# Routing the last tile from its residual, with fp32r one-hot products and transposed gathers

**Profile.** One profiled execution on the slowest core, in us unless ns is written; L12 is line 12 of the kernel. 1 busy time (PEld: TensorE's weight loads), 2 busy tenths in 40 slices (PEclk: granted clock), 3 DMA queues, 4 the chain that ended last, 5 costly groups with the idle time before them and its releaser, 6 DMA issues.

```text
span 753.2 us, 12302 instructions
## 1 busy us (share of the span) xinstructions
PE 733.2 (97%) x4760; PEld 554.5 (74%) x4760; DVE 435.3 (58%) x980; ACT 310.1 (41%) x520; POOL 156.3 (21%) x162
## 2 busy tenths in 40 slices
PE   7899999999999999999999999999999999999996
PEld 5444354545455454578999999999999998888885
DVE  5423456666666663768975455555555565565631
ACT  2122212121212121355555556555565665656631
POOL 2132130505050401123510301310211211120201
PEclk9999999999999999999999999999999999999999
DMA  9999999999999999940645635745665656674602
GB/s 312 402 418 418 396 403 414 407 413 404 418 402 419 401 420 400 371 152 30 208 151 195 168 122 193 199 166 198 174 222 167 214 184 209 234 207 175 175 2 29
DMA packets 36477, 199.40 MB, mean 265 GB/s; under 512 B 4716, under 2 KB 5372, under 8 KB 15680
## 3 DMA queue, kind: packets, MB, share of 16 engines
q1 hardware_dynamic: 29912, 186.74, 64.5%
q0 software_dynamic: 4704, 9.14, 6.4%
q10 hardware_dynamic: 1800, 2.70, 1.1%
HBM read 188.19 MB, written 10.37 MB: 264 GB/s over the span
## 4 chain that ended last, share of the span: by engine, by line
PE 85%; DMA 7%; DVE 3%; SPq 2%; issue 1%; ACT 1%; POOL 0%; POOLq 0%
PE ps L854 11%; PE ps L813 9%; PE ps L1078 8%; PE ps L1080 8%; PE ps L1079 8%; PE ps L1100 4%; PE ps L1101 4%; PE ps L1102 4%; PE ps L1109 4%; PE ps L1110 4%; PE ps L1111 4%; PE ps L869 3%; DMA arena<-in_w_qkv 3%; DMA arena<-in_ctx 3%; PE ps L781 2%; PE ps L788 1%
## 5 line engine op out<-in xcount | busy, mean ns | idle before, releaser
L485 POOL TENSOR_TENSOR small<-small 128x1 f32<-128x1 f32 x64 | 24.4, 381 | 547.8 <-DVE yb_space L1709 196.2
L1080 PE MATMUL ps<-xT,low_a 128*128 128x288 f32 (+5 forms) x384 | 110.2, 287 | 0.0
L1291 ACT ACTIVATE hid<-ps 128x288 f32<-128x288 f32 (+5 forms) x128 | 50.6, 395 | 141.8 <-PE ps L1080 139.4
L1678 DVE TENSOR_TENSOR h_ring<-hid,h_ring 128x288 fp32r<-128x288 f32 (+5 forms) x128 | 55.6, 435 | 83.6 <-ACT h_ring L1296 83.6
L854 PE MATMUL ps<-arena 128*64 128x512 f32 (+1 forms) x416 | 95.4, 599 | 1.6 <-DMA arena<-in_ctx 0.8
L1530 DVE TENSOR_TENSOR low_a<-w_raw_a,high_b 128x2048 fp32r<-128x2048 f32 x32 | 73.3, 2291 | 37.8 <-ACT high_b L1218 37.8
L813 PE MATMUL ps<-arena 128*64 128x512 f32 x384 | 85.9, 596 | 1.1 <-DMA arena<-in_ctx_turned 0.8
L1158 ACT COPY arena<-ps 128x512 f32<-128x512 f32 (+2 forms) x90 | 42.0, 526 | 100.7 <-PE ps L788 62.8
L1078 PE MATMUL ps<-xT,high_b 128*128 128x288 f32 (+5 forms) x256 | 74.9, 293 | 0.0
L1079 PE MATMUL ps<-xT,high_b 128*128 128x288 f32 (+5 forms) x256 | 73.4, 287 | 0.0
L1080 PEld LDWEIGHTS ps<-xT,low_a 128*128 128x128 f32 x384 | 72.5, 189 | 0.0
(11 more groups left out here) (219 smaller groups left out, 1629.9 us busy)
## 6 DMA issues: line engine op xcount, KB each, us to landing
arena<-in_ctx_turned SPq DMA_DIRECT2D x48, 1024.0 KB, 22.8
arena<-in_ctx SPq DMA_DIRECT2D x48, 1024.0 KB, 18.9
w_raw_a<-in_w SPq DMA_DIRECT2D x48, 1024.0 KB, 4.9
w_raw_b<-in_w SPq DMA_DIRECT2D x16, 1024.0 KB, 4.8
arena<-in_mask SPq DMA_DIRECT2D x8, 800.5 KB, 21.4
tokens_x<-arena SPq DMA_DIRECT2D x11, 256.0 KB, 13.1
arena<-in_w_qkv SPq DMA_DIRECT2D x8, 256.0 KB, 4.7
out<-res SPq DMA_DIRECT2D x8, 256.0 KB, 9.2
```

The lines of the kernel that those rows point to most:

```text
L1080: mm = pe.matmul(o, w_low[2 * f][:, cols], high[:, k, 0:w.width], start=False, stop=(k == KC - 1))
L1291: nc.scalar.activation(hid[:, c % 2, 0:w.width], bank(c % UP_BANKS)[:, 0:w.width], ACT.Gelu).then_inc(gelu_done, 1)
L1678: dve.tensor_tensor(h_ring[:, c % RING, 1, 0:w.width], hid[:, c % 2, 0:w.width], h_ring[:, c % RING, 0, 0:w.width].bitcast(F32), ALU.subtr ...
```

**Timings so far.**

| | before |
|---|---|
| median of 3 runs | 754.7 us (754.33 to 756.3) |
| the profiled execution's own time | 754.9 us |
| its span in the profile | 753.2 us |
| TensorE (PE) busy | 733.2 us, 97% |
| VectorE (DVE) busy | 435.3 us, 58% |
| ScalarE (ACT) busy | 310.1 us, 41% |
| TensorE busy from 340 to 350 us | 9.21 of 10 us |
| DMA share from 340 to 350 us | 0.15 |
| DMA share from 60 to 300 us | 1.01 |
| granted TensorE clock, mean | 0.998 of full speed |

**Task.**

```python
x = x + _L0_xattn_ref(_layernorm(x), ctx_1024, ctx_1024, mask, gamma, beta)
x = x + _L0_attn_ref(_layernorm(x), W_qkv, W_out)
x = x + _L0_ffn_ref(_layernorm(x), router_w, expert_w1, expert_w2)

def _L0_ffn_ref(x, router_w, expert_w1, expert_w2):
    scores = xf @ router_w.T
    top_v, top_i = jax.lax.top_k(scores, 2)
    routing_w = jax.nn.softmax(top_v, axis=-1)
    for e in range(8):
        w_e = jnp.sum(jnp.where(top_i == e, routing_w, 0.0), axis=-1)
        h = jax.nn.gelu(xf @ expert_w1[e].T, approximate=False)
        out = out + h @ expert_w2[e].T * w_e[:, None]
```

**Patch.** For the last tile alone, the transposes and the router work on the residual rows (`tile_of(LAST)`) instead of the normalized ones. The router's weights are centred for it (each expert's mean over the 512 inputs is subtracted, formed by a product with ones in the setup), and the factor 1/deviation enters where the two gates' ratio is formed. The normalization itself stays and is written later, and its rows are split into a high and a low part for two fp32r one-hot products per chunk in place of one fp32 product. Gathered rows reach PSUM by transposes in place of products with the identity. Around this, the previous tile's transposes, router and ranks, the ratios, the gates and the position sums are placed elsewhere in the engines' lists.

```diff
@@ setup, TensorE and VectorE
+            router_sums()
+            dve.scalar_tensor_tensor(out=router_centred, scalar=-1.0 / D, in1=rw_sb, op0=ALU.mult, op1=ALU.add,
+                                     in0=bank(bank_at("centre", 0))[:, 0:EXPERTS].unsqueeze(1).to_broadcast([P, KC, EXPERTS])
+                                     ).then_inc(copied[False], 1)
@@ TensorE
+            def router_sums():
+                pe.wait_ge(rw_in, 16)
+                o = open_fill("centre", 0)
+                for k in range(KC):
+                    mm = pe.matmul(o[:, 0:EXPERTS], ones, rw_sb[:, k, :], start=(k == 0), stop=(k == KC - 1))
+                mm.then_inc(filled, 1)
             def turn_second(t):
-                pe.wait_ge(xn2_ready, t + 1)
-                turn_rows("xr", t, xr[t % 2])
+                if t == LAST:
+                    wait_copied(pe, "out", LAST)
+                    turn_rows("xr", LAST, tile_of(LAST))
+                else:
+                    pe.wait_ge(xn2_ready, t + 1)
+                    turn_rows("xr", t, xr[t % 2])
@@ first_rows
-                                  start=(t == 0), stop=False)
+                                  start=(t == 0), stop=False, is_transpose=True)
@@ hot_rows
-                    mm = pe.matmul(bank(k)[:, 0:WIDTHS[0]], xr[t % 2][:, k * P:(k + 1) * P], hot[t % 2],
-                                   start=False, stop=(t == LAST))
-                    if t == LAST:
-                        mm.then_inc(x_turned, 1)
+                    o = bank(k)[:, 0:WIDTHS[0]]
+                    if t < LAST:
+                        pe.matmul(o, xr[t % 2][:, k * P:(k + 1) * P], hot, start=False, stop=False)
+                    else:
+                        pe.matmul(o, xn_parts[:, 0, k, :], hot_last, start=False, stop=False)
+                        if k == 0:
+                            pe.wait_ge(xn_split, TILES + 1)
+                        pe.matmul(o, xn_parts[:, 1, k, :], hot_last, start=False, stop=True).then_inc(x_turned, 1)
@@ TensorE, order
             own_scores(LAST)
+            turn_second(LAST - 1)
             values(LAST, range(1, KC - 1))
             turn_own_probs(LAST)
             values(LAST, range(KC - 1, KC))
-            turn_second(LAST - 1)
+            router(LAST - 1)
             weigh(LAST)
-            router(LAST - 1)
-            first_rows()
+            first_rows(range(2))
+            ranks(LAST - 1)
             turn_second(LAST)
-            keep_busy(4, open_fill("rank", LAST - 1))
-            ranks(LAST - 1)
+            first_rows(range(2, len(STATIC[0].tiles)))
             router(LAST)
             hot_rows(LAST - 1, range(KC - 1))
+            keep_busy(8, open_fill("rank", LAST))
             ranks(LAST)
@@ ScalarE
+            copy_fill("xr", LAST - 1, xrT, shown=by_chunk)
             copy_fill("u", LAST, uu)
-            copy_fill("xr", LAST - 1, xrT, shown=by_chunk)
...
+            act.wait_ge(xn2_ready, TILES)
+            act.wait_ge(filled, filled_at("u", LAST))
+            act.copy(xn_parts[:, 0, :, :], by_chunk(xr[LAST % 2])).then_inc(xn_high, 1)
@@ VectorE
+            def low_rows():
+                dve.wait_ge(xn_high, TILES + 1)
+                dve.tensor_tensor(xn_parts[:, 1, :, :], xr[LAST % 2].rearrange("p (k t) -> p k t", k=KC),
+                                  xn_parts[:, 0, :, :].bitcast(F32), ALU.subtract).then_inc(xn_split, 1)
@@ VectorE, order
+            second_sum(LAST - 1)
             second_norm(LAST - 1)
             tops(LAST)
...
             copy_pt(LAST)
-            second_norm(LAST)
             route_first(LAST - 1)
-            route_ratio(LAST - 1)
+            second_sum(LAST)
             hot_places(LAST - 1)
             route_rank(LAST - 1)
+            second_norm(LAST)
             route_first(LAST)
-            route_ratio(LAST)
+            low_rows()
+            route_ratio(LAST - 1)
             hot_places(LAST)
             route_rank(LAST)
-            route_second(LAST - 1)
-            route_second(LAST)
+            route_ratio(LAST)
             for k in range(KC):
...
+            route_second(LAST - 1)
+            route_second(LAST)
             dve.wait_ge(count_done, 1)
             own.then_next(dve.tensor_copy(count, bank(6)[:, 0:EXPERTS]))
-            gates(LAST - 1)
-            gates(LAST)
             split_low(STATIC[0], 1)
...
                     low_h(w, c)
+                    if w.kind == 0 and c == 0:
+                        gates(LAST - 1)
+                        gates(LAST)
                     if w.kind == 0 and c in FIRST_SPLITS:
                         split_low(w, FIRST_SPLITS[c])
-                    if w.kind == 0 and c == 2:
+                    if w.kind == 0 and c == 3:
                         count_order()
-FIRST_SPLITS = {0: 2, 1: 3, 3: 4, 4: 5, 6: 6, 7: 7}
+FIRST_SPLITS = {1: 2, 2: 3, 4: 4, 5: 5, 6: 6, 7: 7}
```

More of the change, by code:

```diff
@@ L42 @@
 RING = 4
-COUNT_AT = (5, 9, 13)
-FIRST_SPLITS = {0: 2, 1: 3, 3: 4, 4: 5, 6: 6, 7: 7}
+COUNT_AT = (9, 11, 13)
+FIRST_SPLITS = {1: 2, 2: 3, 4: 4, 5: 5, 6: 6, 7: 7}
 UP_BANKS = 3
@@ L70 @@
 LAST = TILES - 1
+LATE_VALUES = ("u", LAST)
 def fill_order():
@@ L86, in fill_order @@
         yield "vo", 0, n
+    yield "centre", 0, 0
     for r in range(1, TILES):
@@ L98, in fill_order @@
                     ("u", LAST - 1), ("pt", LAST - 1), ("xn", LAST), ("out", LAST - 1), ("g", LAST),
-                    ("s", LAST), ("pt", LAST), ("u", LAST), ("xr", LAST - 1), ("out", LAST),
-                    ("logit", LAST - 1), ("xr", LAST), ("rank", LAST - 1), ("logit", LAST), ("rank", LAST)):
+                    ("s", LAST), ("xr", LAST - 1), ("pt", LAST), ("u", LAST), ("logit", LAST - 1), ("out", LAST),
+                    ("rank", LAST - 1), ("xr", LAST), ("logit", LAST), ("rank", LAST)):
         yield kind, t, 0
@@ L110, in by_act @@
         return t == LAST - 1
-    return n % 2 == 0 if kind in ("wq", "wk", "m") else kind not in ("vo", "out", "qr", "logit", "rank")
+    return n % 2 == 0 if kind in ("wq", "wk", "m") else kind not in ("vo", "centre", "out", "qr", "logit", "rank")
 ACTS = [by_act(kind, t, n) for kind, t, n in FILLS]
@@ L129, in bank_at @@
         return n
+    if (kind, t) == LATE_VALUES:
+        return NBLK - 2
     return NBLK + FILL[kind, t, n] % BANKS
@@ L253, in build @@
         own_space = sb("own_space", [P, 2 * P + KC * EXPERTS])
+        router_centred = sb("router_centred", [P, KC, EXPERTS])[:]
         row_no = sb("row_no", [P, PLACES], I32)[:]
@@ L268, in build @@
             pass
+        with (nc.sbuf_tensor("before_hot", [P, 42632 + WIDTHS[0]], F32), nc.sbuf_tensor("hot_last", [P, WIDTHS[0]], F32R) as hot_row):
+            hot_last = hot_row[:]
         high_c = sb("high_c", [P, 2, WBLK], F32R)
@@ L337, in build @@
         rest = [view(42632 + i * 2 * D, 2, D) for i in range(RESTS)]
-        hot = [arena[:, 42632 + i * WIDTHS[0]:42632 + (i + 1) * WIDTHS[0]] for i in range(2)]
+        hot = arena[:, 42632:42632 + WIDTHS[0]]
         zeros = arena[:, 43400:43400 + D]
@@ L751, in open_fill @@
             def open_fill(kind, t, n=0):
-                if (prev := bank_before(kind, t, n)) is not None:
+                if (kind, t) == LATE_VALUES:
+                    pe.wait_ge(masked, 2 * TILES)
+                elif (prev := bank_before(kind, t, n)) is not None:
                     act, count = prev
@@ L902, in weigh @@
                 pe.matmul(o, prT, uu, start=True, stop=True).then_inc(filled, 1)
-            def turn_second(t):
-                pe.wait_ge(xn2_ready, t + 1)
-                turn_rows("xr", t, xr[t % 2])
+            def router_sums():
[4 more added lines that the diff above has]
+                mm.then_inc(filled, 1)
+            def turn_second(t):
+                if t == LAST:
[4 more added lines that the diff above has]
+                    turn_rows("xr", t, xr[t % 2])
             def router(t):
                 wait_copied(pe, "xr", t)
-                if t == 0:
-                    pe.wait_ge(rw_in, 16)
+                if t == LAST:
+                    wait_copied(pe, "centre", 0)
+                weights = router_centred if t == LAST else rw_sb
                 o = open_fill("logit", t)
                 for k in range(KC):
-                    mm = pe.matmul(o[:, 0:EXPERTS], xrT[:, k, :], rw_sb[:, k, :], start=(k == 0), stop=(k == KC - 1))
+                    mm = pe.matmul(o[:, 0:EXPERTS], xrT[:, k, :], weights[:, k, :], start=(k == 0), stop=(k == KC - 1))
                 mm.then_inc(filled, 1)
@@ L922, in ranks, with first_rows @@
                 pe.matmul(o, before_me, both[par], start=False, stop=True).then_inc(filled, 1)
-            def first_rows():
+            def first_rows(tiles):
                 pe.wait_ge(masked, 2 * TILES)
                 pe.wait_ge(att_read, TILES)
+                wait_copied(pe, "u", LAST)
                 w = STATIC[0]
-                for t, (a, m) in enumerate(w.tiles):
+                for t in tiles:
```

(23 more changed lines are left out.)

**Estimate beforehand.** Between last attention tile and first expert, some 15 us, a dependent chain sets the time, TensorE waiting for VectorE. Terms: 1.0 - 0.3 + 0.3 + 0.4 - 0.4 = 1.0 us gained, hence 753.7 us, range 751.9 to 755.4.

**After the run.** New time over old: 0.9965, so close to no change.

The changed kernel takes 752.8 us (median of 13 executions, 750.58 to 754.52), the kernel before, timed beside it, 755.25 us (13 executions, 753.81 to 756.33). The ratio is 0.9965, 95% interval 0.9954 to 0.9975: 2.45 us by the medians.

What follows compares the result with a forecast made beforehand.

Steps and rivals of the forecast that it cites:

- The norm off the chain: Last tile, between residual sum and transposes: 3.0 us norm leaves the chain, ends near 343.0; last routing 1.0 us earlier.
- Low part and previous ratio: VectorE's low part of the normalized rows and previous tile's ratio precede the last one-hot matrix: about 0.3 us lost.
- One-hot products in fp32r: Last one-hot products, 2.22 us, should take about half, but ScalarE's copies set the pace: only about 0.3 us gained.
- Position sums in, gates out: VectorE before the split for the first down product: gates leave, shorter position sums come, another 0.4 us gained.
- Gathered rows off the chain: Gathered rows, between last attention tile and first expert: claimed to lie off the chain, with no term in the sum.
- The router sums in the setup: Setup: router sum adds some 0.5 us of TensorE, a 0.32 us wait hides part, so 0.4 us is lost.
- The named way to slower: Previous tile's routing delays the residual sum over 2 us; low part and setup product pure cost: 755.6 us; slower 0.1.

**Why the prediction was right in direction and too small.**

The forecast was 753.7 us, 1.0 us under the 754.7 us known then. The change gained 2.45 us by the medians (752.8 against 755.25 us), inside the stated range of 751.9 to 755.4 us. The ratio, 0.9965, falls among the outcomes "faster by over 0.3%", which were given a chance of 0.2, though its interval (0.9954 to 0.9975) reaches across that line. That the range held is in part luck: the three executions at a mean clock of 0.998 or more took 750.58 to 751.43 us, below the range, and what kept the median inside it are stretches at half clock, which the forecast did not have.

The main cause is the routing of the last tile from its residual. The last choice of experts no longer follows norm, transposes, copy and router in a row: the last three run beside the norm. Take the stretch between the last tile's first transposes and the first down product. It was 28.54 us before, and 25.87 us with the change and filler transposes that hold TensorE's clock at full speed. Of these 2.67 us, 1.87 us are won up to the start of the last tile's ranks (19.62 us into the stretch before, 17.75 us with the filler) and 0.80 us behind it. With the residual routing alone undone, and filler again holding the clock, the stretch took 28.24 us, 2.37 us more; some 0.4 us of that is filler that stands in the chain only there (an estimate from the rows), so about 2.0 us are this part. That kernel took as long as the one before (ratio 0.9996, interval 0.9980 to 1.0012).

The profiled execution of the changed kernel shows less, 26.92 us, since TensorE's clock fell to half in the stretch. There the ranks start only 0.61 us earlier than before, and the rest is 1.01 us shorter. Set against the trace of the kernel before that also ran at half clock for a while at about 304 us, TensorE's work ends 2.37 us earlier, close to the 2.45 us of the medians: 0.60 us of it are won ahead of the stretch, 1.62 us in it and 0.15 us behind it. The 0.60 us come with no step that the runs isolate (see the router sums below).

Point by point:

- *The norm off the chain, a net 1.0 us.* Right mechanism, and the term that was mis-sized. The prediction put the end of the norm 2.0 us later than before, behind the previous tile's router and comparisons, and so the last choice of experts 1.0 us earlier. The norm's end came 1.25 us later within the stretch (342.54 - 326.43 against 340.98 - 326.12), since most of the previous tile's comparisons ran under the weighting: the residual sum began only 0.72 us later. The choice came 1.94 us earlier (16.02 us into the stretch instead of 17.96 us).
- *Low part and previous ratio, 0.3 us given back.* At full clock it was about 0.1 us: the one-hot matrix began 0.97 us after the end of the choice, before 0.89 us. In the profiled execution something larger stood there, which the prediction had not named. TensorE's granted clock fell to 0.50 for 3.4 us, the previous tile's one-hot products took 2.98 us in place of 1.70 us, and the last ranks waited for TensorE until 345.44 us though their input was ready at 344.06 us. With nine filler transposes around the last router the clock stayed at 1.00 and the stretch was 1.05 us shorter. This is shown in the traces; the medians (752.8 and 752.5 us) do not tell the two kernels apart.
- *One-hot products in fp32r, 0.3 us.* Put back to fp32 alone, the stretch was 0.64 us longer. The forecast had ScalarE's copies set the pace behind the products; in the chain of waits it is VectorE's four splits, 1.55 us.
- *Position sums in, gates out, 0.4 us.* With VectorE's list put back alone it was 1.06 us longer. The position sums had formerly run while TensorE did the 2.22 us of fp32 products; with shorter products they hold the split back. From the start of the last ranks on, the kernel with the old list took 8.93 us, no less than the kernel before (8.92 us) with its fp32 products, against 7.91 us with the whole change. So the two parts pay together, 1.01 us where the forecast had 0.7, and the shorter products alone show no gain.
- *Gathered rows off the chain.* Wrong in the new order: with fp32 products instead of transposes the stretch was 0.9 us longer, because eight of them precede the previous tile's ranks, which the norm now waits behind.
- *The router sums in the setup, 0.4 us lost.* Right at their own place, not seen further on. The sums take 0.95 us of TensorE, not 0.5 us; from the last low part of the values to the first context products it takes 1.91 us (56.59 to 58.50 us), in both traces of the kernel before 1.43 us (57.40 to 58.83 us in the first), so 0.48 us are lost. But the third tile's probability transposes start at 118.24 us, before at 119.59 us and 118.81 us, and at 117.78 to 119.19 us in the six runs that vary the change. A wait of TensorE for a context load got shorter here. Ahead of the block at 92 us it was idle 0.8 us in both traces of the kernel before; in the changed kernel there is no such wait (0.2 and 0.3 us in two of the six):

```profile
92.72 3.65 PE L813 MATMUL ps<-arena 128*64 128x512 f32 x16 [0.82 <-DMA arena<-in_ctx_turned]
```

```profile
90.58 0.66 PE L799 MATMUL ps<-cst,arena 128*128 128x128 f32 x4
91.34 3.65 PE L824 MATMUL ps<-arena 128*64 128x512 f32 x16
```

The DMA share is 1.01 in that part of the kernel, so the added work probably took the place of a wait that was to come; no run tried it. Why the start is even somewhat earlier stays open as well; traces of one kernel differ by 0.8 us there.

The parts undone one by one (0.64, 1.06, 0.9 and about 2.0 us) do not add up to the 1.62 us gained in the profiled stretch, nor to the 2.67 us at full clock. They were taken from the changed order, in which each leans on the others.

The named way to slower, the previous tile's routing holding the residual sum back by over 2 us, did not occur: the sum began 0.72 us later.

**What to carry to other kernels.**

Where a normalization only shifts and scales rows ahead of a linear step, move both past that step: center the weights once, apply the scale later, and let the transposes, copy and product run beside the norm. Size such a change by what no longer follows the late result (here three operations on two engines), not by the operation that moves. And look at what the reordering leaves TensorE to do in the gap: a chain that gets shorter through less work may lose part of it to the clock (here 1.05 us of 26.92 us, in one pair of traces).

**What the runs showed of the hardware.**

TensorE's granted clock took two levels in the stretch, 1.00 (2.4 GHz) and 0.50 (1.2 GHz). In the changed kernel with the routing from the normalized rows put back, and no filler, TensorE idled 3.05 us for the norm; the clock was at 0.52 in the next two microseconds, and then at 0.50. At that level the router took 1.88 us in place of 1.06 us. The Trainium skill, "TensorE: Matmul & The Clock Gate", Part 1, says that "the default state is throttled, and activity releases the throttle"; that agrees with this drop.

Less expected: in the changed kernel the clock fell without such an idle stretch, after three microseconds of transposes, small products and one idle time of 0.37 us; and with 22 filler transposes in that same wait for the norm (2.62 us), and nine more around the router, the clock stayed at 1.00. Which property of the work decides was not isolated: fp32 products in place of the gathered rows' transposes did not hold the clock, the nine transposes around the router did, each in one trace. Nor does the work ahead tell it alone: from 302 to 304 us TensorE was busy 1.22 of 2 us in the changed kernel's trace, which then fell to half clock, and 1.21 of 2 us in that of the run from the normalized rows without filler, which stayed at 1.00 there.
